# The prologue of a four-layer kernel: chunk 0's stacked queries and keys picked by TensorE, ternary weights on GpSimd

### What does this kernel compute?

```python
x = x + _layernorm(_L0_attn_ref(_layernorm(x), WQ, WK, WV, WO))
x = x + _layernorm(_L0_ffn_ref(_layernorm(x), fast_b, w_fc, w_proj, u, v, gate))
x = x + _layernorm(_L1_attn_ref(_layernorm(x), W_in, conv_w, ..., W_out))
x = x + _layernorm(_L1_ffn_ref(_layernorm(x), W, b, lora_down, lora_up, down_aux, up_aux))

def _bitlinear(x, w_latent):
    scale = clip(mean(abs(w_latent), axis=1, keepdims=True), 1e-05, None)
    tern = clip(round(w_latent / scale), -1.0, 1.0)
    w = w_latent + stop_gradient(tern - w_latent)
    return x @ (w * scale).T
# feed-forward: h = _bitlinear(x, w_fc) + gate * (x @ v.T @ fast_b.T @ u.T)
#               out = _bitlinear(relu(h)**2, w_proj)
```

### Which lines change?

Chunk 0's parts no longer pass through HBM: TensorE multiplies each block of 32 feature rows by a 0/1 matrix `pick` that puts them into the stacked rows, and ScalarE and VectorE evict the result; the key's ones are added by a bias. The pad rows of the other chunks are copied by two DMAs from three rows of ones. The order of normalising, projecting and splitting is rearranged. GpSimd computes the ternary weights, and their two products run as jobs of attention, in units 1 and 2. The diff, cut to its core:

```diff
+        PREP_AT = ((1, 1), (2, 1))
...
+                jobs += [("prep", n) for n, at in enumerate(PREP_AT) if at == (u, j)]
...
+            def pad_keys():
+
+                sp.wait_ge(consts, PADS_SET)
+                rows = pad_rows.bitcast(BF16).rearrange("p (a t) -> p a t", a=1)
+                for par in range(2):
+                    r = HALF * par + ROWS
+                    sp.dma_start(ks[r:r + 3, :, CW:], rows.to_broadcast([3, 8, 3 * CW])).then_inc(pads, 16)
...
-            store_parts(0)
-            sp.wait_ge(parts_stored[0], 32)
-            sp.wait_ge(pads, 2)
-            stack_q(0)
+            pad_keys()
             store_parts(1)
-            stack_k(0)
...
-            nc.gpsimd.memset(vaug[:, :, :, DK:], 1.0).then_inc(consts, 1)
-            pool.wait_ge(consts, 15)
-            nc.gpsimd.memset(arena_k[32:64, :], two_ones).then_inc(pads, 1)
-            pool.wait_ge(pads, 1)
-            nc.gpsimd.memset(arena_k[96:P, :], two_ones).then_inc(pads, 1)
-            pool.wait_ge(pads, 2)
+            for c in range(CHUNKS):
+                nc.gpsimd.memset(vaug[:, TPC * c:TPC * (c + 1), :, DK:], 1.0).then_inc(consts, 1)
...
+            def ternary(out, w, cols):
+
+                width = w.shape[1] // len(cols)
+                part = [slice(width * n, width * (n + 1)) for n in range(len(cols))]
+                over_s, under_s = tmp_w[:, 0, :], tmp_w[:, 1, :]
+                for t, k in zip(part, cols):
+                    nc.gpsimd.tensor_scalar(over_s[:, t], w[:, t], scl[:, 2, k:k + 1], None, ALU.is_gt)
+                for t, k in zip(part, cols):
+                    ins = nc.gpsimd.tensor_scalar(under_s[:, t], w[:, t], scl[:, 0, k:k + 1], None, ALU.is_lt)
+                after(ins)
+                after(nc.gpsimd.tensor_tensor(over_s, over_s, under_s, ALU.subtract))
+                after(nc.gpsimd.tensor_tensor(under_s, over_s, w, ALU.subtract))
+                after(nc.gpsimd.tensor_tensor(over_s, w, under_s, ALU.add))
+                for t, k in zip(part, cols):
+                    ins = nc.gpsimd.tensor_scalar(out[:, t], over_s[:, t], scl[:, 1, k:k + 1], None, ALU.mult)
+                ins.then_inc(ternary_done, 1)
+
+            pool.wait_ge(scales_done, 1)
+            ternary(tern_pj, w_pj, [HT])
+            pool.wait_ge(ternary_done, 1)
+            ternary(tern_fc.rearrange("p m e -> p (m e)"), w_fc.rearrange("p m e -> p (m e)"), list(range(HT)))
...
+            def stack(m):
+
+                pe.wait_ge(parts_done, m + 1)
+                if m == 0:
+                    pe.wait_ge(resid_done, 2)
+                for v in range(2):
+                    n = 2 * m + v
+                    for pair in range(2):
+                        if n:
+                            pe.wait_ge(stack_dve if pair else stack_act, n)
+                        for s in range(3):
+                            for blk in (2 * pair, 2 * pair + 1):
+                                rows = slice(32 * blk, 32 * blk + 32)
+                                ins = mm(stack_bank(blk), pick[rows, m, s, v, :], parts[rows, 0, m, s, :],
+                                         start=(s == 0), stop=(s == 2), tile_position=(32 * blk, 0))
+                        ins.then_inc(stack_ps, 1)
+
             pe.wait_ge(consts, 6)
+            first_transpose(0)
             qkv(0)
+            first_transpose(1)
+            stack(0)
             qkv(1)
+            stack(1)
...
+            def prepare(n):
+
+                pe.wait_ge(ternary_done, n + 1)
+                slot_free("prep", n)
+                b = job_banks("prep", n)[:, 0, :]
+                for m in range(HT):
+                    cols = slice(P * m, P * (m + 1))
+                    if n == 0:
+                        ins = mm(b[:, cols], tern_pj[:, cols], centre[:, :], start=(m == 0), stop=(m == HT - 1),
+                                 skip_group_check=True)
+                    else:
+                        mm(b[:, cols], tern_fc[:, m, :], ident[:, :], start=(m == 0), stop=False, skip_group_check=True)
+                        ins = mm(b[:, cols], q1[:, :], uT[:, cols], start=False, stop=(m == HT - 1),
+                                 skip_group_check=True)
+                ins.then_inc(prep_pe, 1)
...
+            def take_stack(m):
+                for v in range(2):
+                    act.wait_ge(stack_ps, 4 * m + 2 * v + 1)
+                    if m == 0:
+                        ins = f(stack_to(m, v, 0), banks[:, 1:3, :], ACT.Copy)
+                    else:
+                        ins = f(stack_to(m, v, 0), banks[:, 1:3, :], ACT.Identity, bias=k_ones[:, 0:1])
+                    ins.then_inc(stack_act, 1)
...
-            for c in range(CHUNKS):
+            def first_stats(c):
                 dve.wait_ge(x_in[c], 16)
                 pre_stats(0, c)
...
+            first_stats(0)
             pre_norm(0, 0, 0)
+            first_stats(1)
+            first_stats(2)
             pre_norm(0, 0, 1)
             residual(0)
+            low_parts(0)
+            first_stats(3)
             pre_norm(0, 0, 2)
-            low_parts(0)
+            dve.wait_ge(consts, HEAD_ROWS_SET + 4)
+            take_stack(0)
             residual(1)
             dve.wait_ge(weights_in, 16 * N_WEIGHTS)
+            weight_scales()
+            take_stack(1)
+            low_parts(1)
...
-            ternary(tern_pj[:, :], w_pj[:, :], HT).then_inc(prep_dve, 1)
-            dve.wait_ge(prep_dve, 2)
-            for m in range(HT):
-                ins = ternary(tern_fc[:, m, :], w_fc[:, m, :], m)
```

More of the change, by code:

```diff
@@ L116, in build @@
         sp_a, sp_b = ring[:, 0:2, :], ring[:, 2:4, :]
+        pad_rows = c_rep[0:3, 0:3 * CW // 2]
         carry = sb("carry", [P, GROUPS])
@@ L131, in build @@
         sel = sb("sel", [P, SUBS, P])
+        head_rows = sb("head_rows", [P, 2, 2, DK], BF16)
+        pick = sb("pick", [P, 2, 3, 2, P], BF16)
+        k_ones = sb("k_ones", [P, 1])
         gather = sb("gather", [P, SUBS, 32])
         w_qkvo = sb("w_qkvo", [P, 4, D])
-        w_fc = probs[:, 0, 0, :].rearrange("p (m e) -> p m e", m=HT)
-        w_pj = probs[:, 0, 1, :]
+        w_fc = stage_q[:, 0:512].rearrange("p (m e) -> p m e", m=HT)
+        w_pj = stage_q[:, 512:1024]
         fb = sb("fb", [RANK, RANK])
@@ L157, in build @@
         u_aux = probs[:, 1, 0, 2 * D:2 * D + UDIM]
[L159 to L160 removed]
+        tern_fc = stage_q[:, 1024:1536].rearrange("p (m e) -> p m e", m=HT)
+        tern_pj = stage_q[:, 1536:2048]
         tmp_w = nrm[:, :, :, :].rearrange("p a i e -> p a (i e)")
@@ L197, in build @@
         two_ones = float(np.array([0x3F803F80], np.uint32).view(np.float32)[0])
+        HEAD_ROWS_SET = 12
+        PADS_SET = HEAD_ROWS_SET + 5
+        MASKS_SET = PADS_SET + 8
+        VALUES_SET = MASKS_SET + CHUNKS
+        CONSTS_SET = VALUES_SET + 8
         def q_bank(c, m):
@@ L204, in prep_bank, with stack_bank, stack_to @@
             return bank[6 + n % 2]
+        def stack_bank(blk):
+            return bank[1 + blk] if blk < 2 else bank[4 + blk]
+        def stack_to(m, v, pair):
+            rows = qs[:, 0, :, :] if m == 0 else ks[:, :, 0:CW]
+            return rows[:, 4 * pair + v:4 * pair + v + 3:2, :]
         dxc_ps = banks[:, 0:2, :]
@@ L242, in build @@
         N_WEIGHTS = 22
-        PREP_SLOTS = 11
+        PREP_SLOTS = 9
         consts = sem("consts")
@@ L256, in build @@
         hi_done, resid_done, mid_done = sem("hi_done"), sem("resid_done"), sem("mid_done")
-        parts_stored = [sem(f"parts_stored{c}") for c in range(CHUNKS)]
-        stacked = [sem(f"stacked{c}") for c in range(CHUNKS)]
+        parts_stored = {c: sem(f"parts_stored{c}") for c in range(1, CHUNKS)}
+        stacked = {c: sem(f"stacked{c}") for c in range(1, CHUNKS)}
+        stack_ps, stack_act, stack_dve = sem("stack_ps"), sem("stack_act"), sem("stack_dve")
         pads = sem("pads")
+        scales_done, ternary_done = sem("scales_done"), sem("ternary_done")
         scores_ps, scores_max = sem("scores_ps"), sem("scores_max")
@@ L507, in _ @@
             nc.gpsimd.tensor_scalar(centre[:], ident[:], 1.0 / D, None, ALU.subtract).then_inc(consts, 1)
+            nc.gpsimd.memset(k_ones[:], 0.0).then_inc(consts, 1)
+            chained(nc.gpsimd.memset(head_rows[:], 0.0), 8)
+            for g in range(4):
+                chained(nc.gpsimd.affine_select(out=head_rows[:], in_=head_rows[:], compare_op=ALU.not_equal, fill=1.0,
+                                                base=-32 * g, pattern=[[-2 * DK, 2], [-DK, 2], [-1, DK]],
+                                                channel_multiplier=1), HEAD_ROWS_SET - 3 + g)
@@ new lines, in _ @@
+            for r in (32, 96):
+                chained(nc.gpsimd.memset(k_ones[r:r + 32, :], 1.0), HEAD_ROWS_SET + r // 32)
+                chained(nc.gpsimd.affine_select(out=k_ones[r:r + 32, :], in_=k_ones[r:r + 32, :], compare_op=ALU.is_ge,
```

(181 more changed lines are left out.)

36 lines of the change are left out of this document (17 added, 19 removed).

### What did one profiled run look like?

One profiled execution on the slowest core, in us unless ns is written; L12 is line 12 of the kernel. 1 busy time (PEld: TensorE's weight loads), 2 busy tenths in 40 slices (PEclk: granted clock), 3 DMA queues, 4 the chain that ended last, 5 costly groups with the idle time before them and its releaser, 6 DMA issues.

```text
span 889.5 us, 16034 instructions
## 1 busy us (share of the span) xinstructions
PE 705.9 (79%) x5914; PEld 269.9 (30%) x5914; DVE 714.7 (80%) x1025; ACT 524.2 (59%) x1195; POOL 345.0 (39%) x342
## 2 busy tenths in 40 slices
PE   1777788898999898999998989974666676776675
PEld 0443333333323323332232455531111221221222
DVE  7777877898799999899974164658999999999984
ACT  2522546776778787878888746563333463463552
POOL 9301221111111013010110332000899999999992
PEclk9955879998999999999998999997677977777886
DMA  4340223200200000000000000000000000000000
GB/s 118 86 128 2 52 29 79 26 2 3 37 2 1 2 1 3 1 2 2 2 3 1 1 1 27 28 27 27 0 1 0 1 1 12 1 0 13 1 13 12
DMA packets 20899, 16.70 MB, mean 19 GB/s; under 512 B 3999, under 2 KB 19540, under 8 KB 20820
## 3 DMA queue, kind: packets, MB, share of 16 engines
q1 hardware_dynamic: 20820, 15.67, 7.6%
HBM read 11.01 MB, written 4.46 MB: 17 GB/s over the span
## 4 chain that ended last, share of the span: by engine, by line
PE 38%; DVE 33%; POOL 10%; issue 10%; ACT 7%; DMA 0%; SPq 0%; DVEq 0%; ACTq 0%; POOLq 0%
DVE maxcol L1565 18%; PE bank L796 11%; PE bank L778 6%; POOL arena_v L596 5%; PE bank L759 4%; POOL arena_v L568 4%; DVE arena_v L1807 3%; PE bank L950 3%; DVE xn L1458 2%; ACT probs L1295 2%; DVE arena_v L1654 2%; PE bank L896 2%; PE bank L765 1%; ACT bank L1377 1%; DVE arena_v L1697 1%
## 5 line engine op out<-in xcount | busy, mean ns | idle before, releaser
L1565 DVE TENSOR_REDUCE maxcol<-bank 128x2 f32<-128x1024 f32 (+3 forms) x320 | 323.2, 1060 | 52.0 <-PE bank L765 27.7
L1295 ACT ACTIVATE probs<-bank 128x512 f32<-128x512 f32 (+3 forms) x640 | 300.3, 536 | 90.0 <-PE bank L778 83.9
L553 POOL TENSOR_SCALAR_AFFINE_SELECT probs<-probs 128x256 f32<-128x256 f32 x128 | 52.0, 406 | 412.9 <-ACT probs L1295 412.7
L796 PE MATMUL bank<-probs,arena_v 128*32 128x256 f32 (+3 forms) x2560 | 192.7, 381 | 0.5 <-POOL probs L553 0.5
L950 PE MATMUL bank<-arena_k,sel 32*128 32x512 f32 x512 | 100.3, 839 | 86.2 <-DVE arena_v L1654 81.6
L1807 DVE TENSOR_TENSOR_SCAN arena_v<-bank,carry,arena_v 128x512 f32<-128x512 f32 x128 | 156.9, 1267 | 11.6 <-POOL arena_v L568 10.8
L1377 ACT ACTIVATE bank<-bank,neg_ag 128x512 f32<-128x512 f32 x128 | 79.2, 657 | 128.6 <-PE bank L950 128.6
L596 POOL TENSOR_TENSOR arena_v<-arena_v,c_rep 128x1024 f32<-128x1024 f32 x63 | 148.1, 2350 | 9.1 <-DVE arena_v L1807 4.9
L759 PE MATMUL bank<-arena_k,arena_q 48*128 48x512 bf16 (+3 forms) x640 | 124.5, 373 | 18.4 <-DVE maxcol L1565 15.1
L778 PE MATMUL bank<-arena_q,arena_k 51*128 51x512 bf16 (+3 forms) x640 | 132.7, 368 | 7.3 <-ACT probs L1295 7.2
L568 POOL TENSOR_SCALAR arena_v<-arena_v 128x1024 f32<-128x1024 f32 x64 | 66.9, 1045 | 54.9 <-DVE arena_v L1654 49.7
(11 more groups left out here) (243 smaller groups left out, 682.1 us busy)
## 6 DMA issues: line engine op xcount, KB each, us to landing
split_parts<-parts SPq DMA_DIRECT2D x8, 384.0 KB, 3.6
arena_q<-split_parts SPq DMA_DIRECT2D x48, 64.0 KB
arena_k<-split_parts SPq DMA_DIRECT2D x48, 64.0 KB
x<-in_L_attn_x SPq DMA_DIRECT2D x4, 256.0 KB, 3.1
arena_q<-maxT SPq DMA_DIRECT2D x64, 3.0 KB
parts<-bc_rows SPq DMA_DIRECT2D x4, 256.0 KB
c_rep<-bc_rows SPq DMA_DIRECT2D x4, 256.0 KB
out_x<-x SPq DMA_DIRECT2D x3, 256.0 KB, 2.3
```

Source lines behind the costliest of these rows:

```text
L796: ins = mm(pv_ps[32 * n:32 * n + 32, lo:hi], vaug[:, j, 4 * quad + n, :], probs[:, s % 3, n, lo:hi], start=(j == 0 and part == 0), stop=(j ...
L1295: f(probs[:, s_ % 3, n, q0:CW], st_bank[(4 * s_ + n) % 3][:, q0:CW], ACT.Exp, scale=DK ** -0.5).then_inc(exp_done, 1)
L1565: v.tensor_reduce(maxcol[:, w_ % 2, i, 2 * m:2 * m + 2, g], job_banks("piece", gp)[:, :, 0:w], AX.X, ALU.max).then_inc(scores_max, 1)
```

### How fast was the old version?

| | before |
|---|---|
| time, median of 3 runs (lowest to highest) | 891.06 us (890.21 to 897.05) |
| profiled execution: time | 891.18 us |
| profiled execution: span | 889.5 us |
| TensorE busy (x instructions) | 705.9 us, 79% (x5914) |
| VectorE busy | 714.7 us, 80% (x1025) |
| ScalarE busy | 524.2 us, 59% (x1195) |
| GpSimd busy | 345.0 us, 39% (x342) |
| chain that ended last | TensorE 38%, VectorE 33%, GpSimd 10%, issue 10%, ScalarE 7% |

### What happened to the run time?

The edit saved 0.73% of the run time.

The change makes the kernel faster: the median of 20 runs of each falls from 895.26 us (888.19 to 901.13) to 888.06 us (883.34 to 893.84), a ratio of 0.9927 (95% interval 0.9908 to 0.9947), or 6.5 us of 895 by the ratio.

The account below looks back on a forecast made before the run. The start of attention was taken to bound the kernel, held up by the prologue; first scores 11 us earlier, less about 4 us for jobs in units 1 and 2, net 7 us of 891: 884 us, range 877 to 890.

Parts of the forecast that it names:

- 11 us earlier: At the start of attention: first scores near 49.5 us, not about 60.5, once 12 us of ternary wait and product go.
- 4 us given back in attention: In attention's units 1 and 2: the two ternary product jobs give back about 4 us, each holding one of two score slots.
- The first score at 49.5 us: End of the prologue: TensorE's first score matmul near 49.5 us, where the kernel before had it at about 60.5 us.
- the stall, at some 12 us: Prologue: of 15.30 us for VectorE's first eight normalisations, beside GpSimd's two pad memsets, some 12 us is stall.
- first projection start 9 us earlier: Prologue: the first projection on TensorE starts about 9 us earlier; the change takes the two pad memsets away.
- The stacks give back 10 us before attention: Prologue: chunk 0's 48 picking matmuls and eight evictions come before chunk 1's projection, serialise with it, give back about 10 us.
- the 373 ns of their price: Prologue, TensorE: each of 48 picking matmuls priced at the 373 ns mean of score matmuls, at most 18 us together.
- its 1.1 us for an eviction: Prologue: eight evictions of 1,024 columns at some 1.1 us each, half on VectorE and half on ScalarE.
- The other side: Prologue and attention: slow picks, GpSimd's ternary steps stall VectorE, no earlier attention, products cost 7 us: about 898 us; no chance of its own.

### Why was the prediction right in the sum and wrong in two terms?

The prediction was 884 us, 7 us less, from the first score 11 us earlier and 4 us given back in attention. Measured: 6.5 us less by the ratio (0.9927, 0.9908 to 0.9947), 888.06 us, inside the range of 877 to 890. The two terms were each some 6 us too small; that they cancelled is luck.

The main cause of the outcome: attention starts about 17 us earlier than in two of three profiles of the kernel before (first score at 49.38 us against 66.14 and 67.06 us; in the profile that the prediction was read from, 60.55 us), and the two ternary products, run inside attention, take 9.8 us of that back (the changed kernel without them took 878.3 us). 17 less 9.8 is the 7.2 us between the medians; 11 less 9.8 would be 1 us.

- *The first score at 49.5 us.* It came at 49.38 us. Of the parts, undone one at a time: with chunk 0's stacks made by DMA the kernel took 893.8 us (ratio 0.9984), with GpSimd's pad memsets 892.4 us (0.9961), with the ternary work back in the prologue 888.9 us (0.9945, not told apart from the changed kernel). So without the picks, or without the new pads, most of the gain is gone, and the ternary move about breaks even: it brings the first score 11.0 us forward and costs 9.8 us. The parts overlap and do not add up. The new order, in which chunk 0 is normalised ahead of the other chunks' statistics (from 5.70 us on, before from 9.67 to 10.56), was not undone by itself, and its share stays open.
- *"11 us earlier", measured from 60.5 us.* The step that failed: that first score was read from one profile, in which VectorE began to normalise 0.6 us ahead of the first of GpSimd's two memsets of the key pads, so that chunk 0 waited for one memset. In the two later profiles it began just after, chunk 0 waited for both, until 24.50 us and not 17.49, and the gain is 17 us. The prediction named the stall, at some 12 us, and took it to let the first projection start 9 us earlier; it starts at 9.27 us, 17 us earlier than in those (26.27). The Trainium skill ("SBUF — State Buffer", section "Who interferes with whom") says that a VectorE `tensor_scalar` in a 2-port mode and a GpSimd instruction exclude each other, and that whichever issues first holds the shared ports for its whole length. That VectorE was in such a mode no run here shows by itself; the lengths agree: the longest single normalisation took 7.03 us beside a memset of 6.96 us, where one takes 0.34 us as a rule, and 0.6 to 0.9 us in VectorE's start decided 7 us of time.
- *The two ternary products, as jobs in attention's units 1 and 2, give back 4 us.* The mis-sized term: they give back 9.8 us. They do not fill gaps. At a granted clock of 0.50 (1.2 GHz) their matmuls last 2.05 and 5.8 us (in the prologue of the kernel before 1.5 and 5.8 us), and they stand in the chain that ended last, between VectorE's row maxima, so that 7.4 us show at once. Nor was the low clock the whole of it: with the products in units 9 and 10, where the first one's matmuls took 275 and not 421 ns, the last row maxima still came 7.1 us later than without products, and the kernel took 888.03 us, the same (its profile lost 2.8 us more in a stretch of the Mamba layer, at a granted clock of 0.90 and not 1.00). Where those 7.1 us come from stays open.
- *The stacks give back 10 us before attention.* About right: their two stretches on TensorE last from 15.14 to 21.9 and from 26.13 to 30.6 us, 11 us together. The picks last 0.38 us each, near the 373 ns of their price (a mean over score matmuls of four widths), but they overlap, and the 48 fill 5.8 us and not 18; waits for the evictions fill the rest. No row that the prediction names shows its 1.1 us for an eviction; the eight took 1.02 to 1.28 us. With the stacks made by DMA and a buffer of its own for chunk 3's parts, TensorE's prologue ended at 38.7 and not at 47.8 us, 9 us earlier, but the first score then waited for the stacks to land.
- *The other side* (GpSimd's ternary steps stall VectorE): it happened in small. Eight small products on VectorE took 4.46 us beside them and 1.65 us without.

### What carries over to other kernels?

Work moved out of a prologue into a stage that is bound by the same engines is not hidden there (here 9.8 us for matmuls of 2.05 and 5.8 us): price it at its full length, and ask whether the move pays more than that. A long GpSimd memset beside short VectorE work is worth replacing even when VectorE seems to have time (here 4.3 us for the pads of three chunks), and a DMA round trip early in a kernel costs again in whatever queues behind it. Where runs spread by more than the gain, take a second profile of the kernel before: one trace may show only one of its modes.

### What did the runs show of the hardware that was not expected?

- Two cases of one race in the kernel before: VectorE's normalisations begin at 9.67 us or at 10.28 us against a memset at 10.25 or 10.27 us, and TensorE has their result at 17.49 or 24.50 us. The later start goes back to the statistics of the other chunks, and these to when the input landed (6.11 us in the first profile, 6.53 and 7.02 us in the others).
- With chunk 0 stacked by DMA and a buffer of its own for chunk 3's parts, the 24 stack DMAs of chunk 0 (64 KB each) landed at 51 us though the last was issued at 37.9 us; from 40 to 50 us the DMA engines moved 102 GB/s and were busy to 0.64, with two stores of 384 KB behind the stacks.
- In the kernel with the stacks by DMA, taking away one wait of a chain of DMAs (for the store of chunk 1's parts, 13.1 us) moved the first score by 3 us only and the time not at all.
- One stretch of the Mamba layer took 14.7 us at a granted clock of 1.00 in eight of the ten profiles and 17.5 us at 0.90 in two, one of them of the unchanged kernel.
